# Two cross attentions: the first three units' loads, scores and row maxima move into the tail of the stage before

### What is the reference?

```python
# c0: 8 heads of 16 channels; q, k, v are projections of x and the context, 512 positions long
# c1: 16 heads of 32 rows of x; k and v are the context itself
weight = softmax(einsum('bct,bcs->bts', q, k), axis=-1)
a = einsum('bts,bcs->bct', weight, v)
x = layernorm(x + project(a))            # c1 has no projection
```

### What does the change do?

`cross_attention` now takes its preceding stage as a function and runs it inside its own phase, after allocating its semaphores. The tiles that the start uses (`q_st`, `k_st`, `v_aug`, `v_raw`, maxima and parts) get fixed addresses (`sb_at`) on tiles that are dead in the preceding stage's tail; the cross attention's eight PSUM banks are allocated over that stage's banks (`ps_shared`), and the stages list `sc` first, so that `s1` lies on `sc`. A `Head` object holds the pieces of the start, and the preceding stage calls them:

- **SP** loads the first seven units at the end of batches 11 to 14 of a0 (two, two, two, one) and of batches 12 and 13 of a1 (four and three), behind waits for the last use of the tiles beneath; the values of batch 0, and the minus rows, now one DMA per row from a small tile `minus`, follow in the tail; the maxima of units 0 and 1 are sent last.
- **DVE** sets `minus` and clears `maxes`, takes the 24 row maxima and three transposes between the tail's steps, most of them behind its last step.
- **PE** makes the 24 score steps there.
- **POOL** clears `v_aug` in a memset per batch, and splits units 0 and 1 and places the values at its very end.

In the cross attention itself the start is gone: after the meeting of the engines SP loads the small constants, and the loop begins.

The helper and the calls in `cross_attention`:

```diff
+    def sb_at(self, name, shape, dt, offset):
+        return self.nc.alloc_sbuf_tensor_at(name, shape, dt, offset=FIRST_BYTE + offset)
...
+        class Head:
+
+            units, steps, parts = RING - 1, AHEAD * 2 * KT, NBS
+
+            def load(self, sp, j):
+                load_q(sp, 0, j)
+                load_k(sp, 0, j)
...
+            def load_minus(self, sp):
+                sp.wait_ge(minus_set, 1)
+                for row in MINUS_ROWS:
+                    sp.dma_start(k_st[row:row + 1, :, :, :].bitcast(plain).rearrange("p u h t -> p (u h t)"),
+                                 minus[:, :].bitcast(plain)).then_inc(minus_ld, 16)
+
+            def send(self, sp):
+                for j in range(AHEAD - 1):
+                    send_max(sp, 0, j)
+
+            def scores(self, pe, first, last):
+                for n in range(first, last):
+                    scores(pe, 0, n // (2 * KT), n // 2 % KT, n % 2)
+
+            def clear(self, dve):
+                nc.vector.memset(minus[:, :].bitcast(F32), MINUS).then_inc(minus_set, 1)
+                nc.vector.memset(maxes[:, :, :], 0.0).then_inc(maxes_zero, 1)
+                dve.wait_ge(maxes_zero, 1)
+
+            def maxes(self, dve, first, last):
+                for n in range(first, last):
+                    row_max(dve, 0, n // (2 * KT), n // 2 % KT, n % 2)
+                    if n % (2 * KT) == 2 * KT - 1:
+                        turn_max(dve, 0, n // (2 * KT))
+
+            def ones(self, pool, c):
+                done = c * SHARE
+                nc.gpsimd.memset(v_aug[:, c, :, :, :], 1.0 if SHARE == 1 else 0.0).then_inc(v_ones, 1)
...
+            def split(self, pool):
+                split_max(pool, 0, 0)
+                place_v(pool, 0, 0)
+                for j in range(1, AHEAD - 1):
+                    split_max(pool, 0, j)
+
+        earlier(Head())
...
-                for j in range(AHEAD):
-                    for tt in range(KT):
-                        for i in range(2):
-                            scores(0, j, tt, i)
...
-                k_flat = k_st[:, :, :, :].rearrange("p u h t -> p u (h t)")
-                nc.vector.memset(k_flat[32:64, 0:2, :].bitcast(F32), MINUS).then_inc(ones_low, 1)
-                nc.vector.memset(k_flat[32:64, 2:RING, :].bitcast(F32), MINUS).then_inc(ones_low, 1)
...
 # grouped_attention (a0): SP, PE, DVE, POOL
+                    if b >= B - 5:
+                        for j in range((b + 5 - B) * 2, min((b + 6 - B) * 2, head.units)):
+                            head.load(sp, j)
                 store_part(k_stack, 1, B - 1)
                 store_part(q_stack, 0, B - 3)
+                sp.wait_ge(st_full, 8 * B)
+                sp.wait_ge(next_v_stored, 16)
+                head.load_values(sp)
+                head.load_minus(sp)
                 store_part(q_stack, 0, B - 2)
                 store(B - 1)
                 store_part(q_stack, 0, B - 1)
+                head.send(sp)
...
+                pe.wait_ge(exp_done, 8 * B)
+                head.scores(pe, 0, 2)
                 project_query(B - 2)
                 project_o(B - 1, 0)
                 project_o(B - 1, 1)
+                head.scores(pe, 2, 6)
                 project_query(B - 1)
+                head.scores(pe, 6, head.steps)
...
+                dve.wait_ge(st_full, 8 * B)
+                head.clear(dve)
                 normalize(B - 1)
                 times_sin(1, B - 3)
+                head.maxes(dve, 0, 2)
                 residual(B - 1)
                 moments(B - 1)
                 times_sin(1, B - 2)
+                head.maxes(dve, 2, 4)
                 finish_norm(B - 1)
+                head.maxes(dve, 4, 6)
                 times_sin(1, B - 1)
+                head.maxes(dve, 6, head.steps)
```

The calls in `squared_attention` (a1), for SP, PE, DVE and POOL:

```diff
+                    if b in (B - 4, B - 3):
+                        for j in range((b + 4 - B) * 4, min((b + 5 - B) * 4, head.units)):
+                            head.load(sp, j)
+                    if b == B - 2:
+                        sp.wait_ge(v_full, B)
+                        head.load_values(sp)
+                        head.load_minus(sp)
                 store(B - 1)
                 store_parts(B - 2)
                 store_parts(B - 1)
+                head.send(sp)
...
+                    if b == B - 2:
+                        pe.wait_ge(square_done, NJ * B)
+                        head.scores(pe, 0, 2)
                     values(b)
                     sums(b)
+                    if b == B - 1:
+                        head.scores(pe, 2, 4)
                     if late(b - 1):
                         project_o(b - 1)
                 project_o(B - 1)
+                head.scores(pe, 4, head.steps)
...
+                    if b == B - 2:
+                        head.clear(dve)
+                        head.maxes(dve, 0, 2)
                     normalize(b)
                     if late(b - 1):
                         layer_norm(b - 1)
                         finish_norm(b - 1)
+                head.maxes(dve, 2, 4)
                 layer_norm(B - 1)
                 finish_norm(B - 1)
+                head.maxes(dve, 4, head.steps)
...
+                    if b == B - 1:
+                        head.ones(pool, 0)
                     if b > 0:
                         power(b - 1)
                     if b > 1 and not late(b - 1):
                         split(b - 2)
+                head.ones(pool, 1)
                 power(B - 1)
                 split(B - 2)
                 split(B - 1)
+                head.split(pool)
```

More of the change, by code:

```diff
@@ L16 @@
 LN_EPS = 1e-5
+FIRST_BYTE = 16512
 TWO_MINUS_ONES = -(1.0 + 0xBF80 / 2 ** 23)
@@ L84, in cross_attention @@
     STACK_LOADS = 32 * (len(Q_RUNS) + len(K_RUNS))
+    MINUS_ROWS = [64 * half + ROWS + m for half in range(2) for m in range(MP)]
     MINUS = TWO_MINUS_ONES if dt == BF16 else -1.0
@@ L136, in cross_attention @@
+        q_st, k_st, v_aug, v_raw, minus, maxes, m_t, m_rest, m_parts = [
+            ph.sb_at(f"{tag}_{name}", shape, kind, place[name]) for name, shape, kind in early]
+        s1_ps, st_ps, o_ps = ph.ps_shared([(f"{tag}_s1", [P, 2, 2, L]), (f"{tag}_st", [P, BANKS, L]), (f"{tag}_o", [P, L])])
+        names = ("const_ld passed_dve passed_pool passed_sp minus_set minus_ld maxes_zero v_ones v_placed s1_full max_done st_full "
                  "exp_done av_done o_copied o_moved sums_moved recip_done recip_stored recip_moved o_normed proj_full "
@@ L184, in to_load, with load_rows @@
             return not (first and jb < n)
+        def load_rows(sp, dst, src, it, j, runs):
+            b, s = it * NBS + j // NG, j % RING
+            for half in range(2):
+                h = head_of(j, half * 2)
+                for row, block, n in runs:
+                    r = 64 * half + row
+                    sp.dma_start(dst[r:r + n, s, :, :].bitcast(plain),
+                                 src[bass.ds(b, 1), h:h + SHARE + 1:SHARE, block:block + n, :].rearrange("o i r t -> (o r) i t")
+                                 ).then_inc(stack_ld[s], 16)
@@ new lines, in load_q, with load_k, load_v, send_max @@
+        def load_q(sp, it, j):
+            load_rows(sp, q_st, q_stack, it, j, Q_RUNS)
+        def load_k(sp, it, j):
+            load_rows(sp, k_st, k_stack, it, j, K_RUNS)
+        def load_v(sp, b, i):
+            sp.dma_start(v_raw[:, i % 2, :, :],
+                         v_rows[bass.ds(b, 1), :, :].rearrange("o (k p) c -> p (o k) c", p=P)
+                         ).then_inc(v_ld[i % 2], 16)
+        def send_max(sp, it, j):
+            u = it * RING + j
+            sp.wait_ge(m_stored[j % 2], 16 * (it * (RING // 2) + j // 2 + 1))
+            if begun(u - 1):
+                sp.wait_ge(st_full, (u - 2) * EXPS + 1)
+            sp.sem_inc(passed_sp, 1)
+            for half in range(2):
+                for m in range(MP):
+                    src = m_dram[bass.ds(u, 1), :, m, 32 * half:32 * half + 32].rearrange(
+                        "o (a r) c -> (o r) a c", a=4)
+                    row = 64 * half + ROWS + m
+                    dst = q_st[row:row + 1, j % RING, :, :].bitcast(plain).rearrange("p h t -> p (h t)")
+                    sp.dma_start(dst, src[0:RW, :, :]).then_inc(m_ld[j % 2], 16)
@@ new lines, in scores @@
+        def scores(pe, it, j, tt, i):
+            s = j % RING
+            u = (it + j // RING) * RING + j % RING
+            if tt == 0 and i == 0:
+                pe.wait_ge(stack_ld[s], STACK_LOADS * (it + j // RING + 1))
+            n = u * (2 * KT) + tt * 2 + i
+            if begun(n - 1):
+                pe.wait_ge(max_done, n - 1)
+            for half in range(2):
+                r = 64 * half
+                mm = nc.tensor.matmul(s1_ps[:, i, half, :], q_st[r:r + ROWS, s, i, tt * P:(tt + 1) * P],
+                                      k_st[r:r + ROWS, s, i, :], start=True, stop=True)
+            mm.then_inc(s1_full, 1)
@@ L289, in _ @@
             def _(pe):
```

(2 more changed lines are left out.)

322 lines of the change are left out of this document (132 added, 190 removed).

### What does the profiler show before the change?

One profiled execution on the slowest core, in us unless ns is written; L12 is line 12 of the kernel. 1 busy time (PEld: TensorE's weight loads), 2 busy tenths in 40 slices (PEclk: granted clock), 3 DMA queues, 4 the chain that ended last, 5 costly groups with the idle time before them and its releaser, 6 DMA issues. The chain is left out here.

```text
span 3414.6 us, 57593 instructions
## 1 busy us (share of the span) xinstructions
PE 2991.2 (88%) x21843; PEld 1749.2 (51%) x21844; DVE 2118.2 (62%) x2692; ACT 1531.2 (45%) x2642; POOL 935.6 (27%) x1397
## 2 busy tenths in 40 slices
PE   7998959999499959999996999599999995889997
PEld 4444313333266638888884676222222223767785
DVE  4666768998235443544444344799999991562167
ACT  3222317777423223333331333189999994321132
POOL 4454442333100001111110345423333331001154
PEclk9999969999689989999997999699999997999998
DMA  3222354554310034445443122323333323339976
GB/s 121 74 86 79 95 130 128 159 156 122 109 47 30 6 90 122 138 144 166 123 146 103 44 87 74 116 77 100 95 95 94 100 71 108 90 124 372 400 239 181
DMA packets 369573, 413.32 MB, mean 121 GB/s; under 512 B 61121, under 2 KB 245953, under 8 KB 368066
## 3 DMA queue, kind: packets, MB, share of 16 engines
q1 hardware_dynamic: 210832, 251.76, 23.6%
q10 hardware_dynamic: 135938, 100.69, 9.6%
q0 software_dynamic: 22528, 57.19, 5.5%
HBM read 299.82 MB, written 108.92 MB: 120 GB/s over the span
## 5 line engine op out<-in xcount | busy, mean ns | idle before, releaser
L394 ACT ACTIVATE c_probs<-c_st 128x512 f32<-128x512 f32 x1536 | 834.6, 597 | 211.9 <-PE c_st L320 199.7
L433 DVE TENSOR_REDUCE c_maxes<-c_s 128x2 f32<-128x1024 f32 x768 | 898.9, 1211 | 24.0 <-PE c_s L301 22.6
L337 PE MATMUL c_o<-c_probs,c_v_aug 128*32 128x256 f32 x6144 | 495.1, 394 | 46.9 <-ACT c_o_raw L404 28.9
L301 PE MATMUL c_s<-c_k_st,c_q_st 48*128 48x512 bf16 (+1 forms) x1536 | 343.5, 444 | 70.4 <-DMA c_k_st<-c_k_dram 42.6
L320 PE MATMUL c_st<-c_q_st,c_k_st 51*128 51x512 bf16 (+1 forms) x1536 | 318.8, 393 | 5.6 <-DVE c_y L459 4.8
L301 PEld LDWEIGHTS c_s<-c_k_st,c_q_st 48*128 48x128 bf16 (+1 forms) x1536 | 100.5, 128 | 402.9 <-issue 228.0
L337 PEld LDWEIGHTS c_o<-c_probs,c_v_aug 128*32 128x32 f32 x6144 | 124.3, 108 | 316.4 <-issue 215.2
L2932 DVE TENSOR_TENSOR f_w_lo<-f_w_raw,f_w_hi 128x1536 fp32r<-128x1536 f32 x64 | 118.1, 1845 | 105.6 <-ACT f_w_hi L2853 105.4
L320 PEld LDWEIGHTS c_st<-c_q_st,c_k_st 51*128 51x128 bf16 (+1 forms) x1536 | 143.7, 126 | 54.1 <-issue 21.5
L2853 ACT ACTIVATE f_w_hi<-f_w_raw 128x1536 fp32r<-128x1536 f32 x64 | 95.3, 1488 | 91.5 <-PE f_out_ps L2803 61.1
L2999 POOL CAST f_parts<-f_ctx 128x512 bf16<-128x512 f32 x16 | 11.7, 729 | 443.3 <-DMA f_ctx<-in_ctx 443.3
(11 more groups left out here) (415 smaller groups left out, 5978.5 us busy)
## 6 DMA issues: line engine op xcount, KB each, us to landing
f_w_raw<-in_f_win ACTq DMA_DIRECT2D x96, 256.0 KB, 3.1
f_w_raw<-in_f_wup ACTq DMA_DIRECT2D x96, 256.0 KB, 3.4
f_w_raw<-in_f_wdown ACTq DMA_DIRECT2D x96, 256.0 KB, 3.6
c_o_dram<-c_o_raw SPq DMA_DIRECT2D x64, 256.0 KB, 2.5
f_x<-x_dram SPq DMA_DIRECT2D x48, 256.0 KB, 4.3
c_k_dram<-f_parts ACTq DMA_DIRECT2D x96, 128.0 KB, 2.7
c_q_dram<-a_parts SPq DMA_DIRECT2D x96, 128.0 KB, 2.5
c_q_st<-c_q_dram SPq DMA_DIRECT2D x128, 96.0 KB, 2.2
```

Source lines behind the costliest of these rows:

```text
L301: mm = nc.tensor.matmul(s1_ps[:, i, half, :], q_st[r:r + ROWS, s, i, tt * P:(tt + 1) * P], k_st[r:r + ROWS, s, i, :], start=True, stop=True)
L337: mm = nc.tensor.matmul(o_ps[32 * h:32 * h + 32, queries], v_aug[:, (j // NG) % NBS, st, head_of(j, h), :], probs[:, (st * 4 + i * 2 + hal ...
L394: nc.scalar.activation(probs[:, e % 8, :], st_ps[:, st_bank(j, e), :], ACT.Exp).then_inc(exp_done, 1)
L433: nc.vector.tensor_reduce(maxes[:, j % 2, :].rearrange("p (h r) -> p h r", h=2)[:, :, i * KT + tt], s1_ps[:, i, :, :], AX.X, ALU.max).then ...
```

### How long did it take before?

| | us |
|---|---|
| median of three runs | 3419.94 |
| profiled execution: its own time | 3416.38 |
| profiled execution: span | 3414.6 |
| first DMA after the meeting of the engines at c0's start | 470.83 |
| first exponential of c0 | 507.78 |
| first exponential of c1 | 2215.18 |

### Did it help?

Faster: a run takes 1.3% less time than it did.

The changed kernel takes **3375.24 us** (median of 4 runs, 3370.40 to 3379.34) where the kernel before, beside it, takes 3416.64: a ratio of 0.9872, 95% interval 0.986 to 0.9885, which is clear of 1. In a later measurement the same kernel took 3379.20 us, a ratio of 0.9886 (0.987 to 0.9903). The profiled execution took 3375.08 us, its span is 3373.3 us; 3375.0 was forecast for the span.

What follows compares the result with a forecast made beforehand. VectorE was taken to bound both cross-attention starts; gains of 22.8 and 16.8 us, 39.6 off a 3414.6 us span, gave 3375.0, plus 1.78 for the execution and 3.56 for the median: 3380.3 us, range 3368 to 3395.

Steps and rivals of the forecast that it cites:

- VectorE's order bounds both starts: Starts of c0 and c1: other engines wait for VectorE; moving its work into the tails gains 22.8 and 16.8 us.
- The end of VectorE's tail in c0: End of a0's tail: VectorE, with the moved maxima and transposes, is through at 482.08 us.
- The paid pair ahead of `x_new`: a0's tail: two maxima ahead of `x_new` find no hole in VectorE's order and cost their full 2.28 us.
- The 18 maxima with three transposes: End of a0's tail: the work left for VectorE after six maxima are placed, 21.21 us.
- The meeting: Between stages: the engines meet 1.42 us after the last one ends, VectorE, before the loop is free.
- the fetch: Loop start after the meeting: a first fetch of between 0 and 0.49 us, taken as 0.3.
- The port in c1: a1's tail: `x_new` beside GpSimd's memset loses 0.82 us; bounds nothing and the memset's full 1.78.
- The smaller shift ahead of the `x_new` of batch 14: a1's tail: `clear` and two maxima ahead of a normalize, less VectorE's wait of 1.59, delay it by 1.19 us.
- Covers: Other moved work stays hidden: load bursts fit 21.29 us between sends, SyncE is ready about 1.2 us before VectorE, minus rows free.
- The clock: Loop starts of c0 and c1: the same climbs from 0.50 as before (18.7 and 7.8 us), expected within 8 to 19.
- Rival 3: Both loops: clock rises a fixed time after the meeting, so 66 us more at 0.50, 22 us lost, 3402; chance 0.03.
- Rivals 1, 2 and 4: Tails stretch, 3390 to 3396 (0.10); load bursts land on the path, 3419 (0.02); clock fails to climb, kernel slower (0.03).

### Why was the prediction right, step by step?

- **VectorE's order bounds both starts: right.** The first exponentials came 23.9 and 16.95 us earlier; 22.8 and 16.8 were forecast. Each start alone gives its own share. In c0, counted from the sum of the batch before, the gain was 23.6 us in this execution and 22.7 in the second one: the 1 us above the forecast was luck, as the next item shows.
- **The end of VectorE's tail in c0: 482.08 forecast, 481.32 measured.** Larger errors than that cancelled. `clear` took 0.3 instead of 0.5 us. The residual sum `a_y` stood 1.56 us ahead of its place in my chain, mostly since a0's last output projection took 5.40 us (6.52 before). The granted clock was 0.50 for part of that projection, for about 3.4 us here and for 5.5 in the second execution of the changed kernel, where it took 6.38 us. With the old tail in front of a new c1 it took 5.20. The two rows of the changed kernel stand below this item. So the residual sum came 15.34 us behind that of the batch before here and in two other kernels, and 16.3 to 16.7 behind it in the rest with this tail: luck, not the change. The paid pair ahead of `x_new` was 2.27 us as costed, but `x_new` itself grew from 0.54 to 1.50 us, which I had not seen. The 18 maxima with three transposes took 21.24 us (21.21).

```profile
442.00 5.40 PE L1619 MATMUL a_misc<-a_wo,a_o_norm 128*128 128x512 f32 x8 [3.41 <-DVE a_o_norm L1852]
441.85 6.38 PE L1619 MATMUL a_misc<-a_wo,a_o_norm 128*128 128x512 f32 x8 [3.41 <-DVE a_o_norm L1852]
```

- **The meeting: 1.42 forecast, 1.12 and 1.00 measured.** With the fetch (0.2 instead of 0.3) this makes c0's first exponential 1.1 us earlier than forecast.
- **The port in c1: mis-sized.** I took 0.82 us for `x_new` beside the memset; it lost 1.45. The rule that I had set against my row (the Trainium skill, "SBUF — State Buffer", section on the two separate sides: the loser blocks for the whole instruction) comes nearer: the instruction ended at 2138.69, just behind the memset's end at 2138.40. Moving the memset gave back exactly this. My 0.82 came from a row (2168.00) with a GpSimd instruction of 1.15 us beside it, not with a memset of 1.80, and the same effect is what I had not seen in c0. Below are the GpSimd rows beside that one, beside c0's `x_new` before (452.65) and beside it after (453.86):

```profile
2167.93 1.15 POOL L2576 TENSOR_TENSOR a_rest<-a_x_scaled,a_parts 128x512 f32<-128x512 f32 x1
452.86 1.45 POOL L1934 TENSOR_TENSOR a_whole<-a_turned_c,a_turned_s 128x512 f32<-128x512 f32 x1 [0.68 <-POOL a_turned_c L1914]
453.80 1.27 POOL L1975 TENSOR_TENSOR a_part<-a_whole,a_part 128x512 fp32r<-128x512 f32 x1 [0.74 <-ACT a_part L1707]
```

In all three, whichever began first kept its time. `x_new` began 0.06 to 0.09 us behind the GpSimd instruction in the first and third case and beside the memset, and each time it ended 0.28 to 0.29 us behind that instruction's end. Before the change it began 0.21 us ahead in c0 and took 0.54 us, and the GpSimd instruction took 1.45 (1.26 to 1.30 elsewhere in that tail). Eight maxima beside the moved memsets (2160.70 to 2164.65) took 9.11 us, so these lose nothing, as I had said. The smaller shift ahead of the `x_new` of batch 14 (0.91 us for 1.19) and the shorter meeting made up for the error.
- **Covers.** The sends in c1 were ready 1.05 us ahead of VectorE; I had said 1.2, "hidden, but barely", and the two memsets ahead of the first split (4.2 us on GpSimd) were enough to make them come last. In c0 they had 3.2. The rows of minus ones cost 0.85 and 0.63 us each, inside my bounds, and were hidden by the maxima: with the loads alone, a1's end had become later. The loads didn't delay a0: its batches stayed 21.29 us apart. One cover I had not looked at: ScalarE's table load of 1.28 us, which ran inside the old start of c1, now begins at the meeting and ends at 2170.49, 0.02 us ahead of the first exponential, so a shorter way from c1's meeting to its first exponential would gain nothing while it stands there.
- **The clock: as forecast in kind.** Both loops still paid a climb; it was 3 us longer in each than before, and c0's 21.6 us lie outside the 8 to 19 that I had named. Rival 3, a fixed time behind the meeting, would have kept the lower clock to about 537 and 2210; it ended at 504.3 and 2180.3. Rivals 1, 2 and 4 did not come.
- **The whole: 5 us better than the forecast.** The span was off by 1.7 us, 1.2 of it the starts. The other 3.4 are my use of the median: I had carried over that it lay 3.56 us above the profiled execution, and this time it lay 0.16 above. Measured again, the same kernel gave 3379.20. The terms that I named for the lower end of the range add up to 9 us, which gives 3371 and not 3368; the measured time lies above either.

### What carries over to other kernels?

Work can be moved into the tail of the stage ahead at full worth only where the engine that bounds the start has holes there; the rest of it only changes places. So cost it by walking that one engine's order, and ask of every other queue by how much it is ahead at the meeting. A run-ahead that costs time at a start can be what hides a send in the loop: shorten it and the loop may lose several times what the start gains, as with two units ahead. And an instruction put on GpSimd just ahead of one that VectorE needs may cost more than its place in GpSimd's own order tells: price it by the length of that GpSimd instruction, as in the three cases above.

### What did the runs show of the hardware?

- VectorE's normalization of 128 x 512 took 0.55 us alone and 2.00 us when a memset of 1.80 us on GpSimd began 0.09 us ahead of it. Beside GpSimd instructions of 1.15 and 1.27 us that began 0.07 us ahead it took 1.36 and 1.49, and each time it ended 0.28 to 0.29 us behind the GpSimd instruction. Eight row maxima took 9.11 to 9.14 us with or without such memsets beside them.
- The granted clock stayed at 0.50 with TensorE busy for 86% and 90% of the last 22 us of c0's tail, and then for another 15 and 22 us of a loop that kept TensorE busy without a gap; in a run without added matmuls it was 39 us. What decides how long stays open.
- At each of four waits of 1.42 to 1.90 us in one loop the clock fell to 0.50 within 1 us of the wait's end, for 10 to 41 us; behind nine waits of at most 0.73 us in the same loop it stayed at 1.00. The mean was 0.89 over 370 us.
